# Layer 3 of four graph layers: masking on VectorE ahead of relu, and a deeper score pipeline

**Profile.** How to read it: one execution, slowest core, us unless ns; L and a number is a source line. 1 busy time by engine, 2 the same in 40 slices (tenths; PEclk the granted TensorE clock), 3 DMA queues, 4 the chain that set the end, 5 groups by cost and what they waited for, 6 DMA issues and landing times.

```text
span 168.0 us, 3473 instructions; the slowest of 8 cores (165.1 to 168.0 us)
## 1 busy us (share of the span) xinstructions
PE 136.3 (81%) x1253; PEld 110.9 (66%) x1255; DVE 127.6 (76%) x354; ACT 104.0 (62%) x198; POOL 88.1 (52%) x79
## 2 busy tenths in 40 slices
PE   3509889899979989799669729999998889997930
PEld 3507637475766679589657628999994457776830
DVE  1345788898988996879987969598997678889610
ACT  3204657976674767720267569997576898979500
POOL 3229393599999204593563988800239075650000
PEclk9965999999999999999999975999999999999995
DMA  4741996000000000000000000000000000002110
GB/s 109 136 146 4 150 166 122 0 0 4 2 0 0 4 0 0 4 4 4 0 0 0 4 0 0 0 0 4 4 0 4 0 0 0 4 0 62 33 33 10
DMA packets 3604, 4.26 MB, mean 25 GB/s; under 512 B 256, under 2 KB 2304, under 8 KB 3584
## 3 DMA queue, kind: packets, MB, share of 16 engines
q0 software_dynamic: 1152, 2.10, 8.4%
q1 hardware_dynamic: 2432, 1.90, 3.9%
HBM read 5.57 MB, written 0.52 MB: 36 GB/s over the span
## 4 chain that ended last, share of the span: by engine, by line
PE 55%; DVE 18%; ACT 10%; issue 9%; POOL 2%; DMA 2%; DVEq 0%; ACTq 0%; POOLq 0%
PE turned L729 9%; PE out_ps L748 8%; PE scores L423 7%; PE scores L424 6%; PE scores L425 6%; PE out_ps L423 2%; PE scores L658 2%; PE out_ps L424 2%; PE out_ps L425 2%; DVE seen_words L1178 2%; PE scores L660 2%; DVE scores L1081 2%; DMA xs<-in_x 2%; POOL rstd L469 2%; DVE pT L1154 2%
## 5 line engine op out<-in xcount | busy, mean ns | idle before, releaser
L729 PE MATMUL turned<-ident,probs 128*128 128x128 f32 x192 | 27.1, 287 | 6.2 <-ACT probs L881 5.1
L507 POOL TENSOR_SCALAR minus<-code 128x1024 bf16<-128x1024 f16 x8 | 29.2, 3656 | 0.7
L881 ACT ACTIVATE probs<-z,exp_bias 128x1024 f32<-128x1024 f32 x24 | 27.6, 1150 | 2.5 <-DVE exp_bias L918 2.5
L729 PEld LDWEIGHTS turned<-ident,probs 128*128 128x128 f32 x192 | 22.7, 148 | 9.2 <-ACT probs L881 8.4
L469 POOL TENSOR_TENSOR rstd<-var_eps,minus_half 128x2 f32<-128x2 f32 (+1 forms) x11 | 10.3, 936 | 33.3 <-DVE minus_mean L973 33.3
L1154 DVE TENSOR_TENSOR pT<-turned,pT 128x512 f16<-128x512 f32 x32 | 20.5, 683 | 4.2 <-ACT pT L897 4.1
L897 ACT ACTIVATE pT<-turned 128x512 f16<-128x512 f32 x32 | 17.3, 598 | 5.0 <-PE turned L729 5.0
L423 PE MATMUL out_ps<-val_hi,pT 128*128 128x128 f16 x112 | 19.5, 219 | 0.5 <-DVE xs L1168 0.5
L424 PE MATMUL out_ps<-val_lo,pT 128*128 128x128 f16 x112 | 19.5, 219 | 0.0
L425 PE MATMUL out_ps<-val_hi,pT 128*128 128x128 f16 x112 | 19.5, 219 | 0.0
L532 POOL TENSOR_TENSOR z<-s_j,minus 128x1024 f32<-128x1024 f32 (+1 forms) x8 | 16.3, 2056 | 5.2 <-issue 3.2
(11 more groups left out here) (240 smaller groups left out, 354.5 us busy)
## 6 DMA issues: line engine op xcount, KB each, us to landing
code<-in_adj POOLq DMA_DIRECT2D x8, 256.0 KB, 9.7
xs<-in_x SPq DMA_DIRECT2D x2, 256.0 KB, 6.2
w_early<-in_early SPq DMA_DIRECT2D x1, 451.5 KB, 9.7
w_later<-in_later SPq DMA_DIRECT2D x1, 384.0 KB, 9.9
out_x<-xs SPq DMA_DIRECT2D x1, 256.0 KB, 2.3
out_x<-xs SPq DMA_DIRECT2D x1, 128.0 KB, 3.3
out_x<-xs SPq DMA_DIRECT2D x2, 64.0 KB, 1.6
```

What stands on the lines that cost most here:

```text
L507: nc.gpsimd.tensor_scalar(minus[:, r, :], code[:, r, :], 0.0, MASKED, ALU.is_equal, ALU.mult).then_inc(minus_done, 1)
L729: mm = nc.tensor.transpose(turned[:, hf, j * P:(j + 1) * P], probs[:, g % 2, c * P:(c + 1) * P], ident[:, :])
L881: nc.scalar.activation(probs[:, g % 2, :], z[:, g % Z, :], ACT.Exp, bias=exp_bias[:, g % 2:g % 2 + 1], accum_out=row_sum[:, g % 4:g % 4 + ...
```

**Old kernel.**

| what | value |
|---|---|
| time, median of 3 runs | 169.84 us (169.5 to 170.1) |
| span of the profiled execution, slowest core | 168.0 us |
| span of the other cores | 165.1 to 167.5 us |
| busy TensorE, VectorE, ScalarE, GpSimd over the span | 81%, 76%, 62%, 52% |
| first scores of layer 3 / last update of `xs` | 128.08 us / 161.21 us |
| busy in 144 to 148 us: TensorE, VectorE, ScalarE, GpSimd | 4.00, 3.48, 3.62, 2.13 us |

**Computes.**

```python
def _L3_gnn_ref(hidden, adj, A):
    NEG = -9000000000000000.0
    h = hidden
    e = jnp.einsum('bid,kd,bjd->kbij', h, A, h)
    e = jax.nn.leaky_relu(e, negative_slope=0.2)
    alpha = jnp.full(adj.shape, jnp.float32(NEG), dtype=h.dtype)
    for t in range(4):
        alpha = jnp.where(adj == t + 1, e[t], alpha)
    alpha = jax.nn.softmax(alpha, axis=-1)
    return jnp.einsum('bij,bjd->bid', alpha, h)
...
h = jnp.maximum(_layernorm(x, axis=-1), 0.0)
x = x + _L3_gnn_ref(h, adj, L3_gnn_A)
```

**Change tried.** VectorE now reads the raw scores from PSUM, adds `minus` and takes the maximum, all in one pass into `z`; that frees the banks. ScalarE takes `relu(4 z)` from SBUF into a new tile `positive`, GpSimd adds it to `z`, and the exponential has the factor 0.2. The bias of the exponential is worked out from the raw maximum, as -max(m, 0.2 m), in two small instructions. The mask products and `ident_bf` go. `exp_bias` has 4 columns instead of 2, in all layers. The loop of layer 3 has the scores at offset 0 and the transposes at offset 4 (before: scores at 0 but last in the iteration, transposes at 3), and the special places of tile 7's steps go.

```diff
-    "3": (("relu", 1), ("add", 5), ("front1", 2), ("turn", 3), ("exp", 2), "A", ("out", 4), ("front0", 0)),
+    "3": (("front0", 0), ("add", 6), ("front1", 0), ("turn", 4), ("relu", 1), ("exp", 2), "A", ("out", 5)),
...
-                        elif ev[0] == "relu" and ev[2] not in MASKED_ON_PE:
+                        elif ev[0] == "relu":
 
                             _, _, t, g = ev
                             pool.wait_ge(relu3, t + 1)
-                            nc.gpsimd.tensor_tensor(z[:, g % Z, :], z[:, g % Z, :], minus[:, t, :], ALU.add
-                                                    ).then_inc(masked3, 1)
+                            nc.gpsimd.tensor_tensor(z[:, g % Z, :], z[:, g % Z, :], positive[:, t % 2, :], ALU.add
+                                                    ).then_inc(leaky3, 1)
...
-                                if on_pe:
-
-                                    for bank, ks in halves:
-                                        nc.tensor.matmul(bank, ident_bf[:, :], minus[:, t, ks], start=True, stop=False)
...
-                            act.wait_ge(dots_ready, t + 1)
-                            act.wait_ge(probs_ready, g - Z + 1)
-                            nc.scalar.activation(z[:, g % Z, :], pair(t), ACT.Relu, scale=4.0).then_inc(relu3, 1)
+                            act.wait_ge(dots_used, t + 1)
+                            if t >= 2:
+                                act.wait_ge(leaky3, t - 1)
+                            nc.scalar.activation(positive[:, t % 2, :], z[:, g % Z, :], ACT.Relu, scale=4.0
+                                                 ).then_inc(relu3, 1)
...
+                            fifth = layer == 3 and not all_types
+                            if fifth:
+                                act.wait_ge(leaky3, t + 1)
                             nc.scalar.activation(probs[:, g % 2, :], z[:, g % Z, :], ACT.Exp,
-                                                 bias=exp_bias[:, g % 2:g % 2 + 1],
+                                                 bias=exp_bias[:, g % Z:g % Z + 1], scale=0.2 if fifth else 1.0,
...
-                                if t in MASKED_ON_PE:
-                                    dve.wait_ge(relu3, t + 1)
-                                else:
-                                    dve.wait_ge(masked3, masked_on_pool.index(t) + 1)
-                                nc.vector.tensor_tensor_reduce(z[:, g % Z, :], z[:, g % Z, :], pair(t), 0.2, LOWEST,
+                                dve.wait_ge(minus_done, R)
+                                dve.wait_ge(dots_ready, t + 1)
+                                nc.vector.tensor_tensor_reduce(z[:, g % Z, :], pair(t), minus[:, t, :], 1.0, LOWEST,
                                                                ALU.add, ALU.max, mx).then_inc(dots_used, 1)
                                 dve.wait_ge(dots_used, t + 1)
+
+                                low = top_low[:, g % 2:g % 2 + 1]
+                                settled(nc.vector.tensor_scalar(low, mx, -0.2, None, ALU.mult))
+                                nc.vector.scalar_tensor_tensor(exp_bias[:, g % Z:g % Z + 1], mx, -1.0, low, ALU.mult,
+                                                               ALU.min).then_inc(bias_ready, 1)
+                                continue
```

More of the change, by code:

```diff
@@ L20 @@
 KINDS = 4
-MASKED_ON_PE = (0, 1, R - 1)
 EPS = 1e-5
@@ L145, in order_of @@
     beside = {(0, "A"): [("witness_rows",)], (2, "A"): [("witness_count",)], (4, "A"): [("witness_redo",)]}
[L146 to L155, removed]
+    order += tile_loop(LOOPS["3, all types" if all_types else "3"], 3, 2 * R, {} if all_types else beside)
     return order
@@ L206, in four_graph_layers @@
         z = sb("z", [P, Z, N], F32)
+        positive = sb("positive", [P, 2, N], F32)
         probs = sb("probs", [P, 2, N], F32)
@@ L226, in four_graph_layers @@
         top = sb("top", [P, 2, 2], F32)
-        exp_bias = sb("exp_bias", [P, 2], F32)
+        top_low = sb("top_low", [P, 2], F32)
+        exp_bias = sb("exp_bias", [P, Z], F32)
         row_sum = sb("row_sum", [P, 4], F32)
@@ L251, in four_graph_layers @@
         ident = sb("ident", [P, P], F32)
-        ident_bf = sb("ident_bf", [P, P], BF16)
         ones = sb("ones", [P, 1], F32)
@@ L298, in one_pass @@
             act_steps = [ev[1:] for ev in order if ev[0] == "empty" and ev[1] in ENDS_ON_ACT]
-            masked_on_pool = [t for t in range(R) if t not in MASKED_ON_PE]
             split_vals = [ev[1:] for ev in order if ev[0] == "split_val"]
@@ L340, in one_pass @@
             relu3 = sem(tag + "relu3")
-            masked3 = sem(tag + "masked3")
+            leaky3 = sem(tag + "leaky3")
             dots_used = sem(tag + "dots_used")
@@ L486, in _ @@
                                 pool.dma_start(code[:, r, :], adj_rows[r]).then_inc(adj_in[r], 16)
-                            nc.gpsimd.tensor_copy(ident_bf[:, :], ident[:, :]).then_inc(const_set, 1)
                             nc.gpsimd.memset(ones[:, :], 1.0).then_inc(const_set, 1)
@@ L648, in _ @@
                                 if not all_types:
-                                    pe.wait_ge(const_set, 6)
+                                    pe.wait_ge(const_set, 5)
                                 else:
@@ L692, in _ @@
                                 pe.wait_ge(bias_ready, 2 * R)
-                                pe.wait_ge(minus_done, R)
                             qs = slice(t * P, (t + 1) * P)
-                            on_pe = not all_types and t in MASKED_ON_PE
                             for kd in range(kinds):
@@ L712, in _ @@
                                     mm = three(bank, (src_hi[:, kd, qs], src_lo[:, kd, qs]),
-                                               (hT_hi[:, ks], hT_lo[:, ks]), not on_pe, True)
+                                               (hT_hi[:, ks], hT_lo[:, ks]), True, True)
                                 mm.then_inc(dots_ready, 1)
@@ L914, in negated @@
                 def negated(g, mx, op, first, factor):
-                    if g >= 2:
-                        dve.wait_ge(probs_ready, g - 1)
-                    nc.vector.tensor_scalar(exp_bias[:, g % 2:g % 2 + 1], mx, first, factor, op, ALU.mult
+                    if g >= Z:
+                        dve.wait_ge(probs_ready, g - Z + 1)
+                    nc.vector.tensor_scalar(exp_bias[:, g % Z:g % Z + 1], mx, first, factor, op, ALU.mult
                                             ).then_inc(bias_ready, 1)
```

**Effect.** Slower: a run takes 3.8% more time than it did.

The changed kernel took 175.88 us (175.68 to 176.09) against 169.83 us before; the ratio is 1.0378, 95% interval 1.0341 to 1.0414. The profiled execution has a span of 173.9 us on its slowest core (170.9 to 173.9 us over the cores).

A forecast was written before the change was run, and what follows sets the result against it. TensorE was taken to set layer 3's pace. Gains of 0.5 and 1.2 us plus about 0.7 us at the first fill, against about 2 us lost, made some 0.4 us faster: 169.4 us, range 168.3 to 170.8.

The forecast's parts named there:

- two small instructions, about 0.2 us, are added per tile: Layer 3, VectorE: the new bias of the exponential adds two small instructions, about 0.2 us per tile.
- keeps VectorE near 3.2 us a tile: Layer 3: VectorE stays near 3.2 us a tile, under TensorE's pace of 3.51 us between two steady tiles' transposes.
- The first transposes were to come 2.3 us later: Start of layer 3: GpSimd's 2.13 us pass now precedes tile 0's transposes; two more score tiles (2.6 us) pay for it.
- VectorE's large pass kept its 1.22 us: Layer 3: VectorE's pass keeps its 1.22 us, but starts straight after the scores.
- wait about 1 us again at the first eviction: Layer 3's fill: ScalarE does the next relu and exponential (about 2.2 us) before the first eviction; TensorE waits about 1 us.
- The strongest way to the other side: Layer 3: ScalarE becomes the pace; 0.15 us more for each of eight tiles gives 170.7 us; slower had chance 0.28.
- the sum of 0.4 us faster: Whole kernel: gains of 0.5, 1.2 and about 0.7 us against about 2 us lost, some 0.4 us faster.
- the 2 us put down for them: Layer 3, TensorE's losses: about 1 us at the first eviction, about 0.5 us on each of two evictions at the end.

**Why the prediction was wrong.**

**The main cause.** The change adds, per tile, a small VectorE instruction (`scalar_tensor_tensor`, one element per partition) that reads two tensors from SBUF, the memory that holds the kernel's tiles. While GpSimd runs its pass over `z` and `positive`, this instruction stands still until that pass ends. It took 1.45, 0.95, 1.06 and 1.91 us for the tiles 1 to 4 instead of 0.16 us, 4.7 us more in sum. VectorE took its work in order, so the low part of the first tile's transposes, for which ScalarE's copy was ready at about 138.1 us, began at 141.89 us, and TensorE waited 3.78 us for it. With that one instruction written as a `tensor_scalar`, which takes 0.2 m as a scalar per partition, and nothing else changed but the sign of the factor before it, the kernel took 170.39 us, 1.0039 times the time before (interval 1.0002 to 1.0076), instead of 175.88 us, 1.0378 times. In the kernel before, a two-operand instruction in the place of its one-operand bias cost 1.6% (1.0111 to 1.0208). This is shown from both sides.

Both of these runs changed the kind of instruction along with its operands, but the kind is not the cause. The update of `xs` is a `scalar_tensor_tensor` too, with one tensor in PSUM (the memory that TensorE writes) and one in SBUF. In the kernel before, all 24 of its executions over the layers took 0.33 to 0.35 us, whether beside a GpSimd pass (first row; the pass took 2.13 us from 141.43 us) or not (second row):

```profile
143.15 0.33 DVE L1168 SCALAR_TENSOR_TENSOR xs<-out_ps,row_inv,xs 128x128 f32<-128x128 f32 x1
...
155.05 0.33 DVE L1168 SCALAR_TENSOR_TENSOR xs<-out_ps,row_inv,xs 128x128 f32<-128x128 f32 x1
```

The Trainium skill, page "SBUF — State Buffer", section "Who interferes with whom", states that a VectorE instruction with two SBUF inputs contends with a GpSimd instruction that reads SBUF, and that one with at most one SBUF input does not, outside VectorE's two-port performance modes. The trace agrees: the two-operand instruction ends with the pass each time, the small one ahead of it, with one SBUF input, takes 0.15 us, and the large pass, which reads PSUM and `minus`, 1.21 us beside GpSimd.

**The step that failed.** The prediction said that "two small instructions, about 0.2 us, are added per tile" and that this "keeps VectorE near 3.2 us a tile". It gave no row for the 0.2 us; the one such row in layer 3 of the kernel before is a bias with a single tensor operand, 0.15 us. And it took VectorE's time for an instruction to be independent of what GpSimd runs. Alone the two cost 0.15 and 0.16 us, so the price in a quiet moment was near; beside GpSimd one of them costs up to 1.91 us. The trace of before already held the evidence, in layer 2 (timeline of VectorE; then of GpSimd, four passes as one row, the last two of them over 128x1024, and the third by itself; the last fence is VectorE again, just ahead of GpSimd's first pass):

```profile
91.10 3.12 DVE L1107 TENSOR_TENSOR z<-s_j,minus 128x512 f32<-128x512 f32 x2
94.14 2.61 DVE L1178 TENSOR_TENSOR seen_words<-seen_words,code 128x512 int32<-128x512 int32 x1
```

```profile
90.95 7.79 POOL L532 TENSOR_TENSOR z<-s_j,minus 128x512 f32<-128x512 f32 x4 [3.22 <-issue]
...
93.64 2.57 POOL L532 TENSOR_TENSOR z<-s_j,minus 128x1024 f32<-128x1024 f32 x1
```

```profile
90.38 0.68 DVE L1178 TENSOR_TENSOR seen_words<-seen_words,code 128x512 int32<-128x512 int32 x1
```

The line L1178, both of whose tensors lie in SBUF, takes 2.61 us beside GpSimd's passes and 0.68 us just ahead of them. It ends 0.54 us behind the pass in which it began (96.75 and 96.21 us).

**A second cost, not in the prediction at all: the clock.** After the 3.78 us of idle TensorE the granted clock fell to 0.50 for some 3.4 us. With 16 filler products in that gap and the held instruction left as it was, the clock stayed at 1.00 and the kernel took 173.77 us, so this part is about 2 us of the 6.05 us (2.1 us in the medians, 1.6 us in the traces). It hangs on the first: with the bias in one operand TensorE's wait there was 1.24 us, and the clock did not fall.

**What held.** The first transposes were to come 2.3 us later: with the bias written as a `tensor_scalar` they start 136.01 - 127.50 = 8.51 us after the transposes of the last `hn` group, against 133.36 - 127.23 = 6.13 us before, 2.38 us later. In that kernel VectorE worked 3.2 us a tile in the middle of the layer (3.34 us from one low part to the next, 0.15 us of it idle), as forecast. VectorE's large pass kept its 1.22 us. TensorE was to wait about 1 us again at the first eviction: 1.24 us there. The strongest way to the other side, ScalarE as the pace with 0.15 us more per tile, did not happen: relu from SBUF took 1.06 us against 1.03 us from PSUM, and the exponential 1.15 us. (Eight times 0.15 us on top of the forecast 169.4 us would be 170.6 us, not the 170.7 us put down for it.)

**What was mis-sized besides.** Even with the bias in one operand the sum of 0.4 us faster isn't there; the ratio is 1.0039. From the first transposes to the last update of `xs` that kernel takes 161.98 - 136.01 = 25.97 us against 161.21 - 133.36 = 27.85 us, 1.88 us less, where the prediction needed about 2.7 us (2.3 and 0.4). The end has three waits for evictions, 0.38, 0.54 and 0.16 us, and the fill 1.24 us, 2.32 us in all against the 2 us put down for them. The transposes were busy 9.0 us in this stretch instead of 8.6 us, which can be part of the other half microsecond; why that half microsecond is missing stays open.

**What to carry to other kernels.**

Price an instruction by its operands' places as well as by its size: before a VectorE instruction with two SBUF tensors is put beside long GpSimd passes, look in the trace for one that already runs beside them and compare it with the same line alone. Where one operand is a value per partition, the scalar form of the instruction avoids the hold (0.21 us in all eight tiles here). A tiny instruction in an in-order queue can hold up all that stands behind it (here 4.7 us of VectorE), and a long wait of TensorE can cost a second time through its clock (here about 2 us behind 3.78 us).

**What the runs showed of the hardware.**

- Smallness doesn't help against the hold: an instruction of 128x1 took up to 1.91 us, until the GpSimd pass ended. GpSimd itself didn't slow down for it (2.36 us for each of three passes, 2.34 us for the one with the longest hold).
- With larger VectorE instructions the hold went both ways. In layer 2 of the kernel before, GpSimd's pass over 128x1024 took 2.57 us in the two cases where a two-operand VectorE instruction on 128x512 was still running as it began (0.58 us of overlap), and 2.13 to 2.15 us elsewhere.
- VectorE got through between two GpSimd passes that ran back to back (ends at 133.95 and 136.27 us in a row of three passes).
- GpSimd's addition over 128x1024 took 2.13 us with a bf16 and 2.36 us with an fp32 second operand.
- After the same wait of TensorE (3.77 to 3.78 us on every core of the changed kernel) the granted clock fell for different lengths: its mean over 135 to 150 us was 0.89 on five cores and 0.77 on three, about 1.7 and 3.4 us of work lost.
- An fp32 product of the identity with itself, 128x128, took about 0.22 us on TensorE, two records each (3.73 us for 16), against about 0.11 us for an fp32 transpose of the same size (0.87 us for eight in the chain of the kernel before).
